# The second layer's causal mask goes from TensorE to VectorE, and GpSimd's scatters, the routing and the output weights' split get new units

## The diff under test

The mask matmul of the second layer's scores is taken out, and VectorE adds the mask to the diagonal block in PSUM, ahead of the maximum, as a new first operation of each unit. Scatters are issued one to a unit, eight to a batch, and GpSimd no longer waits for each half to land; it waits for those sent before it writes a step's doubled keys. Most of the routing, and the kept rows of the second layer's input, stand at later units. In the second layer the output weights are split in units 19 to 28 of their own step, not in units 3 to 7 of the next one; the step at which the layers meet keeps its old places by way of JOIN.

```diff
--- before.py
+++ after.py
@@ -114,15 +114,15 @@
      6: [("turn_v", 0, 0), ("split_o", 3, -1), ("project", 0, 1)], 7: [("values", 3, -1)], 8: [("project", 1, 1)],
      10: [("output", 0, -1)], 11: [("values", 0, 0)], 12: [("output", 1, -1)], 14: [("project", 2, 1)],
      15: [("values", 1, 0)]},
-    {0: [("project", 3, 0)], 2: [("project", T_V, 0)], 3: [("split_o", 0, -1)],
-     4: [("turn_v", 0, 0)], 5: [("split_o", 1, -1)], 6: [("split_o", 2, -1)],
-     7: [("split_o", 3, -1), ("values", 3, -1)],
+    {0: [("project", 3, 0)], 2: [("project", T_V, 0)], 4: [("turn_v", 0, 0)], 7: [("values", 3, -1)],
      9: [("project", T_K, 1)], 11: [("output", 0, -1)], 14: [("output", 1, -1)],
-     15: [("values", 0, 0)], 17: [("project", 0, 1)], 21: [("project", 1, 1)], 23: [("values", 1, 0)],
-     26: [("project", 2, 1)], 31: [("values", 2, 0)]},
+     15: [("values", 0, 0)], 17: [("project", 0, 1)], 19: [("split_o", 0, 0)], 20: [("split_o", 1, 0)],
+     21: [("project", 1, 1)], 23: [("values", 1, 0)], 25: [("split_o", 2, 0)], 26: [("project", 2, 1)],
+     28: [("split_o", 3, 0)], 31: [("values", 2, 0)]},
 )
 
-JOIN = {3: [("split_o", 0, -1), ("values", 2, -1)], 4: [], 5: [("split_o", 1, -1), ("turn_v", 0, 0)]}
+JOIN = {3: [("split_o", 0, -1), ("values", 2, -1)], 4: [], 5: [("split_o", 1, -1), ("turn_v", 0, 0)],
+        6: [("split_o", 2, -1)], 7: [("split_o", 3, -1), ("values", 3, -1)]}
 
 
 def spread(kind, step, units):
@@ -142,20 +142,21 @@
                  *spread("add_norm", 0, (18, 20, 22, 24)), ("add_rows", 0, 28),
                  *spread("norm_stats", 1, (8, 10, 11, 12)), ("norm_gather", 1, 13), ("norm_scale", 1, 13),
                  *spread("norm_rows", 2, (9, 10, 12, 13)), ("rows", 2, 19, 0), ("rows", 2, 27, 1),
-                 *spread("keep_rows", 2, (24, 25, 27, 28)))
+                 *spread("keep_rows", 3, (10, 12, 13, 14)))
 
 
 
 
 ROUTE = (*spread("route_stats", 0, (15, 16, 18, 19)), ("route_gather", 0, 20), ("route_scale", 1, 5),
-         *spread("route_rows", 1, (6, 7, 8, 9)), ("route_turn", 1, 10, 0), ("route_turn", 1, 12, 1),
-         ("logits", 1, 17), ("route_logits", 1, 18), ("route_exp", 1, 19), *spread("route_top", 1, (20, 21, 22, 24)),
-         ("ranks", 1, 26), *spread("route_slots", 1, (27, 28, 29)), ("scatter", 2, 4, 0), ("scatter", 3, 4, 1))
-TABLE_EARLY = spread("table_early", 2, (1, 2, 3, 6))
+         *spread("route_rows", 1, (6, 8, 10, 12)), ("route_turn", 1, 17, 0), ("route_turn", 1, 19, 1),
+         ("logits", 1, 25), ("route_logits", 1, 27), ("route_exp", 1, 29), *spread("route_top", 2, (1, 3, 5, 6)),
+         ("ranks", 2, 10), *spread("route_slots", 2, (12, 13, 15)),
+         *spread("scatter", 2, (18, 21, 22, 24, 26, 27, 29, 30)))
+TABLE_EARLY = spread("table_early", 2, (17, 18, 20, 21))
 ROUTE_END = (*spread("route_stats", 0, (15,) * QT), ("route_gather", 0, 15), ("route_scale", 0, 15))
 ROUTE_LATE = (*spread("route_rows", 0, (1, 1, 2, 2)), ("route_turn", 0, 4, 0), ("route_turn", 0, 5, 1),
               ("logits", 0, 7), ("route_logits", 1, 0), ("route_exp", 1, 1), *spread("route_top", 1, (2, 3, 4, 5)),
-              ("ranks", 1, 6), *spread("route_slots", 1, (7, 8, 9)), ("scatter", 2, 2, 0), ("scatter", 2, 4, 1),
+              ("ranks", 1, 6), *spread("route_slots", 1, (7, 8, 9)), *spread("scatter", 2, (1, 1, 2, 2, 3, 3, 4, 4)),
               *spread("table_late", 2, (2, 3, 4, 5)))
 
 BEGIN = (("turn_block", 9), ("take_block", 9), ("w13_high", 10, 0), ("w13_high", 10, 1), ("w13_high", 11, 2),
@@ -423,6 +424,7 @@
         k_ready = sem("k_ready")
         v_psum_ready = sem("v_psum_ready")
         scores_ready = sem("scores_ready")
+        scores_masked = sem("scores_masked")
         max_ready = sem("max_ready")
         probs_ready = sem("probs_ready")
         rinv_ready = sem("rinv_ready")
@@ -699,6 +701,9 @@
                     pool.wait_ge(scores_ready, start_of(step - 1))
                 if normalised[0]:
                     pool.wait_ge(pool_norm_ready, normalised[0])
+                for b in range(B):
+                    if sent[b]:
+                        pool.wait_ge(scattered[b], 16 * sent[b])
                 for kv in range(2):
                     rows = slice(kv * D2, (kv + 1) * D2)
                     for half in range(2):
@@ -708,7 +713,7 @@
                 ins.then_inc(k_ready, 1)
                 pool.wait_ge(k_ready, step + 1)
 
-            normalised = [0]
+            normalised, sent = [0], [0] * B
 
             def normalise(unit):
                 i = unit % N_PROB
@@ -718,17 +723,17 @@
                     .then_inc(pool_norm_ready, 1)
                 normalised[0] += 1
 
-            def scatter(b, half):
-                if b == 0 and half == 0:
+            def scatter(b, which):
+
+                if b == 0 and which == 0:
                     pool.wait_ge(rows_cleared, 16 * len(CLEARS))
                 pool.wait_ge(slots_ready, TOPK * (b + 1))
-                for tile in range(2 * half, 2 * half + 2):
-                    for n in range(TOPK):
-                        i = b * QT + tile
-                        pool.indirect_dma_start(out=slot_rows, out_offset=bass.IndirectOffsetOnAxis(
-                            ap=slot_of[n][:, i:i + 1], axis=0), in_=rtok[:, tile, :], in_offset=None)\
-                            .then_inc(scattered[b], 16)
-                pool.wait_ge(scattered[b], 16 * TOPK * 2 * (half + 1))
+                tile, n = which // TOPK, which % TOPK
+                i = b * QT + tile
+                pool.indirect_dma_start(out=slot_rows, out_offset=bass.IndirectOffsetOnAxis(
+                    ap=slot_of[n][:, i:i + 1], axis=0), in_=rtok[:, tile, :], in_offset=None)\
+                    .then_inc(scattered[b], 16)
+                sent[b] += 1
 
             def route(n):
                 for kind, which, of in EVENTS.get(n, []):
@@ -885,10 +890,7 @@
                 for i in range(2):
                     rows = slice(i * D2, (i + 1) * D2)
                     pe.matmul(score_bank[(unit + i) % N_SCORE][:, 0:w], qT[rows, j, q * P:w],
-                              k_both[rows, step % 2, j // 2, 0:w], start=True, stop=False)
-                for i in range(2):
-                    pe.matmul(score_bank[(unit + i) % N_SCORE][:, q * P:w], identity_b[:, :], causal_b[:, :],
-                              start=False, stop=True).then_inc(scores_ready, 1)
+                              k_both[rows, step % 2, j // 2, 0:w], start=True, stop=True).then_inc(scores_ready, 1)
 
             def turn(unit):
                 q = query_tile(unit)
@@ -1355,9 +1357,21 @@
                     dve.tensor_tensor(dst, times_cos[:, i, :], times_sin[:, i, :], ALU.add)\
                         .then_inc(q_ready if t < T_K else k_ready, 1)
 
+            masked = [0]
+
+            def mask(unit):
+                w = (query_tile(unit) + 1) * P
+                dve.wait_ge(scores_ready, unit + 1)
+                corner = score_bank[unit % N_SCORE][:, w - P:w]
+                dve.tensor_tensor(corner, corner, causal[:, :], ALU.add).then_inc(scores_masked, 1)
+                masked[0] += 1
+
             def maximum(unit):
                 i = unit % N_PROB
-                dve.wait_ge(scores_ready, unit + 1)
+                if layer(place_of(unit)[0]) == 1:
+                    dve.wait_ge(scores_masked, masked[0])
+                else:
+                    dve.wait_ge(scores_ready, unit + 1)
                 dve.tensor_reduce(negmax[:, i:i + 1], score_bank[unit % N_SCORE][:, 0:(query_tile(unit) + 1) * P],
                                   AX_X, ALU.max, negate=True).then_inc(max_ready, 1)
 
@@ -1572,6 +1586,8 @@
                     rotate(0, t, piece)
             for n in range(LAST_SLOT):
                 back = n - 2
+                if start_of(FIRST) <= n < ALL_UNITS:
+                    mask(n)
                 if 0 <= back < ALL_UNITS:
                     invert(back)
                 if n < ALL_UNITS:
```

## What the kernel has to compute

```python
# first layer: attention, 16 query heads over 4 key/value heads, D = 128, bias and rotary embedding
h = rmsnorm(layernorm(x)) * w
q, k, v = h @ Wq.T + bq, h @ Wk.T + bk, h @ Wv.T + bv;  q, k = rope(q), rope(k)
x = x + layernorm(softmax(q k^T / sqrt(128) + causal) v @ Wo.T)
# second layer: attention, 32 query heads over 8 key/value heads, D = 64, then a mixture of experts
t = layernorm(x);  h = rmsnorm(t) * w1
y = t + softmax(where(causal, q k^T / 8, lowest)) v @ wo
r = rmsnorm(y) * w2;  top 2 of 8 experts by softmax(r @ gate), their shares normalised to 1
moe = sum over the 2 experts of share * ((relu(r @ w1[e]) * (r @ w3[e])) @ w2[e])     # 256 -> 1024 -> 256
x = x + layernorm(y + moe)
```

## Where the time went without the edit

| | us |
|---|---|
| median of three runs | 2039.33 |
| the profiled execution | 2038.89 |
| its span | 2037.1 |
| TensorE matmuls busy | 1848.6 (91%) |
| VectorE busy | 1406.7 (69%) |
| ScalarE busy | 1305.7 (64%) |
| GpSimd busy | 961.2 (47%) |

### Profiler output for the unedited kernel

One profiled execution on the slowest core, in us unless ns is written; L12 is line 12 of the kernel. 1 busy time (PEld: TensorE's weight loads), 2 busy tenths in 40 slices (PEclk: granted clock), 3 DMA queues, 4 the chain that ended last, 5 costly groups with the idle time before them and its releaser, 6 DMA issues.

```text
span 2037.1 us, 38193 instructions
## 1 busy us (share of the span) xinstructions
PE 1848.6 (91%) x12148; PEld 1406.1 (69%) x12148; DVE 1406.7 (69%) x3638; ACT 1305.7 (64%) x3744; POOL 961.2 (47%) x1132
## 2 busy tenths in 40 slices
PE   4999999999999999999889988999887899999980
PEld 3677777777777666666556655666557799999970
DVE  6988988988886656566546665466554777777756
ACT  3666566656656777777667767677665577777750
POOL 5534534534543443345444543443324555555545
PEclk9999999999999999999989999999999899999995
DMA  3112211311200000000110010000023466555523
GB/s 108 59 57 73 99 58 59 113 58 58 79 27 27 27 27 27 27 27 27 37 37 27 27 37 27 27 27 11 22 104 120 166 217 216 205 195 204 194 94 113
DMA packets 88030, 160.08 MB, mean 79 GB/s; under 512 B 5184, under 2 KB 60992, under 8 KB 87872
## 3 DMA queue, kind: packets, MB, share of 16 engines
q1 hardware_dynamic: 84800, 149.72, 21.5%
q0 software_dynamic: 3072, 8.39, 1.3%
HBM read 127.16 MB, written 30.93 MB: 78 GB/s over the span
## 4 chain that ended last, share of the span: by engine, by line
PE 64%; DVE 15%; ACT 8%; issue 6%; POOL 5%; DMA 1%; POOLq 0%; ACTq 0%; SPq 0%; DVEq 0%
PE bank L913 7%; PE bank L898 7%; PE bank L887 6%; PE bank L1021 4%; PE bank L1023 4%; PE bank L1022 4%; PE bank L908 4%; PE bank L928 3%; PE bank L929 3%; PE bank L930 3%; DVE times_sin L1344 3%; DVE probs L1537 3%; PE bank L837 2%; PE bank L839 2%; PE bank L838 2%
## 5 line engine op out<-in xcount | busy, mean ns | idle before, releaser
L1140 ACT ACTIVATE probs<-bank,negmax 128x128 f32<-128x128 f32 (+3 forms) x768 | 411.2, 535 | 233.2 <-DVE negmax L1361 231.2
L1361 DVE TENSOR_REDUCE negmax<-bank 128x1 f32<-128x128 f32 (+3 forms) x768 | 365.8, 477 | 191.5 <-PE bank L890 171.4
L1151 ACT ACTIVATE probsT<-bank 128x128 f32<-128x128 f32 (+3 forms) x768 | 339.1, 442 | 222.0 <-PE bank L898 218.8
L898 PE MATMUL bank<-identity,probs 128*128 128x128 f32 x1920 | 327.5, 279 | 56.8 <-ACT probsT L1151 29.9
L675 POOL TENSOR_TENSOR w_lo<-w_qkv,w_hi 128x256 fp32r<-128x256 f32 x192 | 162.3, 845 | 372.5 <-ACT w_hi L1079 346.0
L1537 DVE TENSOR_SCALAR probs<-probs,rinv 128x128 f32<-128x128 f32 (+3 forms) x640 | 304.1, 475 | 0.1
L898 PEld LDWEIGHTS bank<-identity,probs 128*128 128x128 f32 x1920 | 215.5, 143 | 120.3 <-issue 61.3
L1021 PE MATMUL bank<-slot_hi,w_hi 128*128 128x256 f32 x736 | 211.1, 287 | 16.1 <-POOL w_lo L746 12.4
L689 POOL TENSOR_TENSOR times_cos<-projected,cosT 128x512 f32<-128x512 f32 x80 | 118.3, 1479 | 227.1 <-ACT projected L1117 225.2
L1023 PE MATMUL bank<-slot_hi,w_lo 128*128 128x256 f32 x736 | 210.1, 286 | 0.0
L1022 PE MATMUL bank<-slot_lo,w_hi 128*128 128x256 f32 x736 | 210.1, 285 | 0.0
(11 more groups left out here) (197 smaller groups left out, 4627.9 us busy)
## 6 DMA issues: line engine op xcount, KB each, us to landing
w_even<-w_in_dram SPq DMA_DIRECT2D x36, 1024.0 KB, 7.1
w_odd<-w_in_dram SPq DMA_DIRECT2D x33, 1024.0 KB, 7.2
slot_rows<-router_T SPq DMA_DIRECT2D x35, 512.0 KB, 5.5
w_qkv<-wa_in_dram SPq DMA_DIRECT2D x16, 768.0 KB, 4.3
w_qkv<-wb_in_dram SPq DMA_DIRECT2D x16, 768.0 KB, 4.3
w_o<-oa_in_dram SPq DMA_DIRECT2D x16, 512.0 KB, 4.4
w_o<-ob_in_dram SPq DMA_DIRECT2D x16, 512.0 KB, 3.9
slot_tok<-slot_rows SPq DMA_DIRECT2D x23, 256.0 KB, 8.3
```

Source lines behind the costliest of these rows:

```text
L898: mm = pe.transpose(turn_bank[unit % N_TURN][:, k * P:(k + 1) * P], probs[:, unit % N_PROB, k * P:(k + 1) * P], identity[:, :])
L1140: act.activation(probs[:, i, 0:w], score_bank[unit % N_SCORE][:, 0:w], ACT.Exp, bias=negmax[:, i:i + 1], accum_out=rowsum[:, i:i + 1]).the ...
L1151: act.activation(probsT[:, j % 2, i, 0:q + 1, q * P:(q + 1) * P], turn_bank[unit % N_TURN][:, 0:(q + 1) * P].rearrange("p (k n) -> p k n", ...
L1361: dve.tensor_reduce(negmax[:, i:i + 1], score_bank[unit % N_SCORE][:, 0:(query_tile(unit) + 1) * P], AX_X, ALU.max, negate=True).then_inc( ...
```

## Timing with the edit

The kernel now needs 0.97% less time.

The changed kernel takes 2020.29 us (median of five runs, 2016.44 to 2024.87) against 2039.33; the ratio is 0.9903, 95% interval 0.9882 to 0.9925, so about 20 us less. The profiled execution took 2017.2 us.

A forecast was written before the change was run, and what follows sets the result against it. TensorE was taken as the limit in the second layer, busy 732.6 of 780 us. 37 us leaving it plus 10 from scatters and split, minus 20 for VectorE, made 27 us less: 2012 us, range 1986 to 2042.

The forecast's parts named there:

- 37 us leave TensorE: Second layer, TensorE: two 128x128 mask matmuls per pair of units go, 33 us on the chain for 456, 37 us for all 512.
- 20 us back: Second layer, light units: VectorE, with 512 added mask operations, sometimes sets the pace; 20 us of the gain taken back.
- forecast share of about 79% for VectorE: Second-layer stretch of 780 us: the added operations, 144 us in all, raise VectorE's busy share from 59% to about 79%.
- 10 us: Second layer, GpSimd: scatters no longer hold it until they land, and the output weights' split no longer crowds its scaling; 10 us gained.
- The reason given for the scatters: GpSimd, second layer: scatters no longer hold it until they land; part of the 10 us counted.
- The strongest way to the other side: VectorE, in program order, becomes pacer; half of 144 us lands ahead of ready matmuls: 25 us lost, 2064 us; chance of slower 0.19.

## Review

### Why the prediction was right on the time and wrong on where it comes from

The main cause of the measured gain is that GpSimd's scatters no longer hold it four in a row ahead of work that TensorE waits for: with the scatters alone changed the kernel took 2001.77 us against 2036.71, 35 us less. The mask's move, taken alone, made it 15.7 us slower (2052.43). The difference of the two, 19 us, is close to the 20 us of the whole change.

- **A gain of about 27 us, 2012 us, was forecast; 2020.29 was measured.** The side and the size came out right by luck: two errors cancel. The forecast had the mask's move at 17 us gained and everything else at 10; measured were 15.7 us lost and 33 us gained.
- **"37 us leave TensorE": the failed step.** It took the chain's share of the mask matmuls, 4.2% of 780 us, as time that goes when they go. With the mask left out altogether, the kernel was only 6.5 us faster than with the mask on TensorE. Over 15 steps TensorE was busy 14.9 us less, but idle 39.4 us instead of 32.0. The mask matmuls had covered waits for the other engines: without them TensorE's weight loads for the transposes waited 53.3 us for the probabilities that VectorE scales, instead of 16.9, and the transposes took 288 ns instead of 278. The Trainium skill, page "Perfetto Trace Analysis", section "Identifying the Most-Contended Engine", says that matmul busy share is no good measure of how near TensorE is to its limit, and names the share of its peak arithmetic and the busy share of weight loads instead. Here matmuls were busy 732.6 and weight loads 477.2 of 780 us, 94% and 61%, and the 6.5 us agree with the warning; the page's reason, that pipelined instructions look smaller in the trace, no run here tests.
- **"20 us back" for VectorE was near.** The operation took 292 ns, against 282 ns assumed, and cost 21 us (changed kernel against the kernel without a mask). The 20 us were an allowance with no sum behind them, so the closeness is partly luck. The forecast share of about 79% for VectorE was a little high: it set all 512 operations against a stretch that holds 463 of them, and 75% was measured. As forecast, the operation delays what follows it and VectorE does not run out of time: over 15 steps of the same matmuls ScalarE's exponentials waited 86.0 us for the maximum instead of 47.3, and TensorE was idle 53.4 us instead of 39.4. Putting the mask behind VectorE's reciprocal instead of ahead of it changed nothing (2019.94 us), which fits a cost that comes from the operation's time between scores and maximum; no other place was tried.
- **"10 us" for the scatters was too small by a factor of more than three.** The forecast saw TensorE's 16.9 us of waits for GpSimd's scaling and the granted clock of 0.93 in the routing stretches, but did not put the two together. In the kernel before, 3.9 us of idle TensorE were followed by 5.4 us at a granted clock of 0.52, the 1.2 GHz level nearly throughout, in which matmuls started 0.21 us apart instead of 0.12. With the scatters alone changed, TensorE's idle time over 15 steps fell by 18.0 us, and the busy time of the same 5023 matmuls by 15.5 us, at a granted clock of 1.00 instead of 0.97. The Trainium skill, page "Perfetto Trace Analysis", section "Matmul Optimizations", says that the matmul engine scales its power with its use, so that matmuls should follow each other closely in batches; this trace agrees, as the granted clock fell behind the idle 3.9 us.
- **The reason given for the scatters was partly wrong.** It was that GpSimd no longer waits until they land. With those waits alone removed the kernel gained 0.6%, of 1.7% with the scatters spread as well. The larger part goes with the issuing: each took 0.96 us and the next followed 0.30 us later, so four in a row held GpSimd for 4.8 us, while the wait behind them was 1.6 us. Whether it was the spreading or the later units that freed it was not separated.
- **The strongest way to the other side**, that VectorE becomes the pacer and half of its added 144 us lands ahead of ready matmuls, did not happen in that size: 21 us of it did. But the mask's move does lose on its own: with it alone the kernel took 15.7 us more.
- **Routing, kept rows and the split of the output weights** at new units brought nothing that shows: 2003.65 us with them and the scatters, 2001.77 us with the scatters alone. wo_lo's waits for scatters vanished from the trace, but TensorE was not waiting for wo_lo as such.

### What to carry to other kernels

When an engine with spare time issues software DMAs between operations that a busy engine waits for, count the issuing itself, here 1.27 us each, and keep a row of them away from work that the busy engine is about to need. Price a stall of TensorE at more than its idle time: look at the granted clock of the stretch behind it. Before moving work off the busiest engine, ask what it would be waiting for without that work. Here the engines form a ring, score to maximum to exponential to transpose, and the mask cost 21 us on VectorE, between scores and maximum, where it had freed only 6.5 us on TensorE.

### What was not expected of the hardware

The clock went with nearly half of the gain from the scatters: 15.5 of 33.4 us over 15 steps, for the same matmuls. Stalls need not be long: with the scatters' waits for landing alone removed, idle times of 1.20 and 1.15 us, 0.66 us of transposes between them, were followed by 3.7 us at a granted clock of 0.54. And taking work away from TensorE made other work of it slower: without the mask matmuls the mean of its transposes rose from 278 to 288 ns. The granted clock does not account for this, since the transposes of the kernel before took 280 ns at 0.97, and those with the mask on VectorE 291 ns at the same 0.97; their weight loads' waits for VectorE's scaling rose with it, 8.6 us before and 65.8 us in the changed kernel.
